# Two epilogue banks used in turn, the third layer normalised by ScalarE, a sixth row block turned by VectorE

**Profile.** How to read it: one execution, slowest core, us unless ns; L and a number is a source line. 1 busy time by engine, 2 the same in 40 slices (tenths; PEclk the granted TensorE clock), 3 DMA queues, 4 the chain that set the end, 5 groups by cost and what they waited for, 6 DMA issues and landing times.

```text
span 1123.7 us, 12766 instructions
## 1 busy us (share of the span) xinstructions
PE 1104.3 (98%) x5080; PEld 917.2 (82%) x5080; DVE 789.8 (70%) x1033; ACT 675.9 (60%) x670; POOL 0.7 (0%) x6
## 2 busy tenths in 40 slices
PE   5999999999999999999999999999999999999998
PEld 4778888888888888888888878888888888888887
DVE  7998766565565543799986698775557666549986
ACT  7885765666566665666666557664344443437663
POOL 0000000000000000000000000000000000000000
PEclk9999999999999999999999999999999999999999
DMA  9999798897798888878888896886555665547996
GB/s 373 389 365 357 281 342 317 316 322 289 286 343 321 327 305 331 316 263 300 307 311 323 296 332 246 321 332 231 203 193 213 230 208 205 206 169 311 348 353 223
DMA packets 56363, 328.71 MB, mean 293 GB/s; under 512 B 6256, under 2 KB 6512, under 8 KB 25072
## 3 DMA queue, kind: packets, MB, share of 16 engines
q1 hardware_dynamic: 56304, 327.90, 79.4%
HBM read 325.78 MB, written 2.10 MB: 292 GB/s over the span
## 4 chain that ended last, share of the span: by engine, by line
PE 80%; DVE 12%; DMA 4%; ACT 3%; issue 2%; SPq 0%; DVEq 0%; ACTq 0%
PE acc L855 25%; PE acc L851 25%; PE acc L852 25%; DVE a_low L616 6%; PE z L798 4%; DVE kept L707 2%; ACT a_high L537 2%; DMA adj_row<-adj_rows 2%; DMA raw<-adj_blocks 1%; ACT u L572 1%; DVE g_low L718 1%; DVE stats L658 1%; DVE u L681 0%; DVE y L627 0%; DVE t L724 0%
## 5 line engine op out<-in xcount | busy, mean ns | idle before, releaser
L616 DVE TENSOR_TENSOR a_low<-raw,a_high 128x2048 fp32r<-128x2048 f32 x244 | 557.2, 2289 | 245.5 <-ACT a_high L537 244.5
L537 ACT ACTIVATE a_high<-raw 128x2048 fp32r<-128x2048 f32 x244 | 466.4, 1914 | 297.8 <-PE acc L855 273.3
L851 PE MATMUL acc<-a_high,g_high 128*128 128x512 f32 x1532 | 602.4, 393 | 12.3 <-DVE g_low L718 12.3
L855 PE MATMUL acc<-a_low,g_high 128*128 128x512 f32 x1532 | 598.2, 390 | 1.6 <-DVE a_low L616 1.6
L852 PE MATMUL acc<-a_high,g_low 128*128 128x512 f32 x1532 | 597.3, 390 | 0.0
L851 PEld LDWEIGHTS acc<-a_high,g_high 128*128 128x128 f32 x1532 | 288.5, 188 | 69.8 <-DVE g_low L718 12.3
L855 PEld LDWEIGHTS acc<-a_low,g_high 128*128 128x128 f32 x1532 | 288.1, 188 | 65.3 <-DVE a_low L616 5.3
L852 PEld LDWEIGHTS acc<-a_high,g_low 128*128 128x128 f32 x1532 | 288.4, 188 | 58.1
L544 ACT ACTIVATE adj_row<-adj_row 128x1024 f32<-128x1024 f32 x128 | 134.4, 1050 | 49.7 <-DMA adj_row<-adj_rows 48.9
L798 PEld LDWEIGHTS z<-w,y 128*128 128x128 f32 x380 | 49.0, 191 | 8.5 <-issue 2.9
L798 PE MATMUL z<-w,y 128*128 128x128 f32 x380 | 50.7, 276 | 2.4 <-DVE t L724 1.2
(11 more groups left out here) (45 smaller groups left out, 159.1 us busy)
## 6 DMA issues: line engine op xcount, KB each, us to landing
raw<-adj_blocks SPq DMA_DIRECT2D x244, 1024.0 KB, 6.4
adj_row<-adj_rows SPq DMA_DIRECT2D x128, 512.0 KB, 6.7
x<-x_t SPq DMA_DIRECT2D x8, 256.0 KB, 6.9
out_t<-x SPq DMA_DIRECT2D x7, 256.0 KB, 6.6
w<-weights SPq DMA_DIRECT2D x1, 448.0 KB, 7.2
b<-biases SPq DMA_DIRECT2D x1, 256.0 KB, 8.5
out_t<-x SPq DMA_DIRECT2D x2, 128.0 KB, 1.7
```

The lines of the kernel that those rows point to most:

```text
L537: nc.scalar.activation(a_high[:, l % SPLIT_SLOTS, :], raw[:, l % RAW_SLOTS, :], ACT.Copy).then_inc(high_split, 1)
L616: nc.vector.tensor_tensor(a_low[:, l % SPLIT_SLOTS, :], raw[:, l % RAW_SLOTS, :], a_high[:, l % SPLIT_SLOTS, :].bitcast(F32), ALU.subtract ...
L851: nc.tensor.matmul(out, g_high[p % 2][:, g_at], high, start=first and k == 0, stop=False)
L855: step = nc.tensor.matmul(out, g_high[p % 2][:, g_at], low, start=False, stop=last and k == KT - 1)
```

**Old kernel.**

| | before |
|---|---|
| median of 3 runs | 1,128.39 us (1,127.14 to 1,130.73) |
| profiled execution's own time | 1,125.5 us |
| its span | 1,123.7 us |
| TensorE matmul busy | 1,104.3 us (98%) |
| VectorE busy | 789.8 us (70%) |
| ScalarE busy | 675.9 us (60%) |
| bytes moved by DMA | 328.71 MB, mean 293 GB/s |
| granted TensorE clock | 1.0 in nearly all slices |

**Computes.**

```python
h = relu(layernorm(x)); x = x + relu(adj @ (h @ W) + bias)            # layer 0: one product
h = relu(layernorm(x))
x = x + relu(adj @ (relu(adj @ (h @ W1) + b1) @ W2) + b2)             # layer 1: two products
h = relu(layernorm(x))                                                # layer 2: two products
t1 = adj @ h; t2 = 2 * (adj @ t1) - h
x = x + h @ K0 + t1 @ K1 + t2 @ K2 + bias
h = relu(layernorm(x)); x = x + (adj @ h) / rowsum(adj) @ W3          # layer 3: one product
```

**Patch.** The banks `z` and `turned` become `z[:, 2, :]`, and each of TensorE's epilogue steps (post, post_kept, transpose) takes the bank that the one before it did not, so it waits for the readers of the step two back. Behind product 2 ScalarE normalises with scale and shift, as at the start (VectorE computes `scale`), and the separate rectification of `kept` by ScalarE is gone: ScalarE's normalisation there is followed by the turn directly. `SPREAD` grows from five row blocks to six. In the list scheduler TensorE's ordinary epilogue steps (not those of the last row block of products 0 to 4) are held to be ready one tile, 681 ns, later.

```diff
@@ -120,27 +120,27 @@
         ("normalize", "DVE", 1300, "deviation"), ("high", "ACT", 620, "normalize"), ("low", "DVE", 690, "high")]
 FRONT = [("evacuate", "ANY", 690, None), ("post", "PE", 900, "evacuate")]
 TURNS = [f"turn{a}" for a in range(P // SQUARE)]
-KEEP = [*((turn, "DVE", 1000, "normalize") for turn in TURNS), ("keep", "ACT", 620, TURNS[-1]),
-        ("post_kept", "PE", 900, "keep"),
+
+SCALED = [*NORM[1:3], ("scale", "DVE", 320, "deviation"), ("normalize", "ACT", 1540, "scale"), *NORM[4:]]
+KEEP = [*((turn, "DVE", 1000, "normalize") for turn in TURNS), ("post_kept", "PE", 900, TURNS[-1]),
         ("add_kept", "DVE", 1380, "post_kept")]
 BIAS = [("bias", "DVE", 690, "post"), ("residual", "DVE", 690, "bias")]
-SPREAD = {(3, row_at(3, i)) for i in range(1, BLOCKS - 2)}
+SPREAD = {(3, row_at(3, i)) for i in range(1, BLOCKS - 1)}
 SPREAD_STEPS = [FRONT[0], *((turn, "DVE", 1000, "evacuate") for turn in TURNS), ("high", "ACT", 620, TURNS[-1]),
                 ("low", "DVE", 690, "high"), FRONT[1], ("add", "DVE", 690, "post")]
 FOLLOW = {
-    START: [("stats", "DVE", 880, None), *NORM[1:3], ("scale", "DVE", 320, "deviation"),
-            ("normalize", "ACT", 1540, "scale"), *NORM[4:]],
+    START: [("stats", "DVE", 880, None), *SCALED],
     0: FRONT + BIAS + NORM,
     1: FRONT + [BIAS[0], ("high", "ACT", 620, "bias"), ("low", "DVE", 690, "high")],
-    2: FRONT + BIAS + NORM + KEEP,
+    2: FRONT + BIAS + NORM[:1] + SCALED + KEEP,
     3: [FRONT[0], ("transpose", "PE", 440, "evacuate"), ("high", "ACT", 620, "transpose"),
         ("low", "DVE", 690, "high"), ("post", "PE", 900, "transpose"), ("add", "DVE", 690, "post")],
     4: FRONT + [("add", "DVE", 690, "post"), ("stats", "DVE", 880, "add"), *NORM[1:]],
     5: FRONT + [("divide", "DVE", 1380, "post")],
 }
 QUARTER, LOAD, HIGH, LOW, SAVE, DEGREE, DEGREE_LOAD, LATENCY = 681, 2900, 1920, 2290, 590, 1260, 1900, 150
-SHARED = {"z": {"post", "post_kept"}, "turned": {"transpose"}}
-RELEASE = {"z": {"bias", "add", "divide", "add_kept"}, "turned": {"low"}}
+
+TAKES = {"post": {"bias", "add", "divide"}, "post_kept": {"add_kept"}, "transpose": {"low"}}
 LATER, PATIENCE = 50000, 400
 DEGREE_FIRST, DEGREE_EVERY = 36, 2.45
 
@@ -148,6 +148,15 @@
 
 URGENT = {(p, row_at(p, BLOCKS - 1)) for p in range(PRODUCTS - 1)}
 PROMPT = {"evacuate", "bias", "residual", "add", *(step for step, *_ in NORM)}
+
+
+def latency(key):
+
+
+    step = key[0]
+    if step in ("tile", "load", "x", "small", "degree_load"):
+        return 0
+    return LATENCY + (QUARTER if step in TAKES and key[1:] not in URGENT else 0)
 
 
 def engine_orders():
@@ -252,7 +261,7 @@
     left = {key: len(before) for key, before in waits.items()}
     came = {}
     free = {"PE": 0.0, "ACT": 0.0, "DVE": 0.0, "DMA": 0.0}
-    held = {"z": None, "turned": None}
+    z_users, z_read = [], set()
     t_users, t_read = [], set()
     orders = {e: [] for e in free}
     tile = 0
@@ -260,24 +269,22 @@
         best = None
         for key, when in ready.items():
             e, step = engine[key], key[0]
-            if any(step in SHARED[what] and held[what] for what in held):
+            if step in TAKES and len(z_users) > 1 and z_users[-2] not in z_read:
                 continue
             if step in ("bias", "add_kept") and len(t_users) > 1 and t_users[-2] not in t_read:
                 continue
-            start = max(free[e], when + (0 if step in ("tile", "load", "x", "small", "degree_load") else LATENCY))
+            start = max(free[e], when + latency(key))
             rank = (start - (PATIENCE if key[1:] in URGENT and step in PROMPT else 0), -1 if e == "PE" and step != "tile" else due[key])
             if best is None or rank < best[0]:
                 best = rank, key
         _, key = best
         e, step = engine[key], key[0]
-        start = max(free[e], ready[key] + (0 if step in ("tile", "load", "x", "small", "degree_load") else LATENCY))
+        start = max(free[e], ready[key] + latency(key))
         free[e] = start + cost[key]
         end = free[e] + (2000 if e == "DMA" else 0)
-        for what in held:
-            if step in SHARED[what]:
-                held[what] = key
-            if step in RELEASE[what] and held[what] and held[what][1:] == key[1:]:
-                held[what] = None
+        if step in TAKES:
+            z_users.append(key)
+        z_read |= {(user, *key[1:]) for user in TAKES if step in TAKES[user]}
         if step in ("bias", "add_kept"):
             t_users.append(key)
         if step in ("residual", "add_kept") or step == "low" and key[1] == 1:
@@ -342,8 +349,7 @@
         inverse = sbuf("inverse", [P, TILES])
 
         acc = psum("acc", [P, ACCS, ROWS])
-        z = psum("z", [P, ROWS])
-        turned = psum("turned", [P, ROWS])
+        z = psum("z", [P, 2, ROWS])
 
         raw_loaded = [semaphore(f"raw_loaded{i}") for i in range(RAW_SLOTS)]
         row_loaded = [semaphore(f"row_loaded{i}") for i in range(DEGREE_SLOTS)]
@@ -419,6 +424,18 @@
             else:
                 engine.wait_ge(y_copied, PLACE["ACT"]["evacuate", p, r])
 
+        RSTD_ORDER = [entry[1:] for entry in ORDER["DVE"] if entry[1] in ("scale", "normalize")]
+
+        def rstd_count(step, p, r):
+
+            return RSTD_ORDER.index((step, p, r)) + 1
+
+        def kept_count(p, r):
+
+            return len(TURNS) * KEPT_ORDER.index((p, r)) + len(TURNS)
+
+        KEPT_ORDER = [(p, r) for _, step, p, r in ORDER["DVE"] if step == TURNS[-1] and p == 2]
+
         def spread_count(p, r):
 
             return len(TURNS) * (PLACE["DVE"][TURNS[-1], p, r] - BLOCKS)
@@ -437,8 +454,11 @@
             q, row = ENDED[ENDED.index((p, r)) - n]
             return (q, row) if q != START else None
 
-        Z_ORDER = [(step, p, r) for _, step, p, r in ORDER["PE"] if step in ("post", "post_kept")]
-        TURNED_ORDER = [(p, r) for _, step, p, r in ORDER["PE"] if step == "transpose"]
+        Z_ORDER = [(step, p, r) for _, step, p, r in ORDER["PE"]]
+        assert set(TAKES) == {step for step, *_ in Z_ORDER} and Z_ORDER[-1] == ("post", *FINAL)
+
+        def z_of(step, p, r):
+            return z[:, Z_ORDER.index((step, p, r)) % 2, :]
 
         T_ORDER = [(step, p, r) for _, step, p, r in ORDER["DVE"] if step in ("bias", "add_kept")]
 
@@ -463,13 +483,20 @@
             else:
                 engine.wait_ge(x_ready, PLACE["DVE"]["residual", q, row])
 
-        def wait_z_free(engine, step, p, r):
+        def final_z(p, r, s):
+
+            k = Z_ORDER.index(("post", p, r)) + ((p, r) == FINAL and s >= 2)
+            return z[:, k % 2, :]
+
+        def wait_z_free(engine, step, p, r, n=2):
 
             k = Z_ORDER.index((step, p, r))
-            if k == 0:
+            if k < n:
                 return
-            last, q, row = Z_ORDER[k - 1]
-            if last == "post_kept":
+            last, q, row = Z_ORDER[k - n]
+            if last == "transpose":
+                engine.wait_ge(g_ready, PLACE["DVE"]["low", q, row])
+            elif last == "post_kept":
                 engine.wait_ge(kept_biased, PLACE["DVE"]["add_kept", q, row])
             elif q in (0, 1, 2):
                 engine.wait_ge(biased, PLACE["DVE"]["bias", q, row])
@@ -583,21 +610,17 @@
                     step = nc.scalar.activation(out, spread[:], ACT.Copy)
                 elif p == 3:
                     act.wait_ge(transposed, PLACE["PE"]["transpose", p, r])
-                    step = nc.scalar.activation(out, turned[:], ACT.Copy)
+                    step = nc.scalar.activation(out, z_of("transpose", p, r), ACT.Copy)
                 else:
-                    if p == START:
+                    if p in (START, 2):
                         act.wait_ge(x_normalized, PLACE["ACT"]["normalize", p, r])
                     else:
                         act.wait_ge(normalized, PLACE["DVE"]["normalize", p, r])
                     step = nc.scalar.activation(out, u[:, parity(p, r), :], ACT.Relu)
                 step.then_inc(g_high_ready, 1)
 
-            def keep(p, r):
-                act.wait_ge(kept_turned, len(TURNS) * PLACE["ACT"]["keep", p, r])
-                nc.scalar.activation(kept[:], kept[:], ACT.Relu).then_inc(kept_ready, 1)
-
             steps = dict(split_high=split_high, degree=degree, evacuate=evacuate, save=save,
-                         deviation=deviation, normalize=normalize, high=high, keep=keep)
+                         deviation=deviation, normalize=normalize, high=high)
             for _, step, p, r in ORDER["ACT"]:
                 steps[step](p, r)
 
@@ -668,7 +691,7 @@
                 k = parity(p, r)
                 dve.wait_ge(std_ready, PLACE["ACT"]["deviation", p, r])
                 nc.vector.reciprocal(rstd[:, k, :], std[:, k, :]).then_inc(rstd_ready, 1)
-                dve.wait_ge(rstd_ready, PLACE["DVE"]["scale", p, r])
+                dve.wait_ge(rstd_ready, rstd_count("scale", p, r))
```

(39 more changed lines are left out.)

**Forecast.** TensorE was taken to bound the kernel, its matmuls back to back for 1,104 of 1,123.7 us. Gains of 2.5 + 0.8 + 0.4 = 3.7 us, less 1.5 us, gave 1,128.4 - 2.2 = 1,126.2 us, 8 in 10 between 1,121.5 and 1,130.5.

**Outcome.** The edit hardly moved the run time (-0.3%).

The kernel after takes 1,124.83 us (median of 11 runs, 1,122.44 to 1,127.12); the kernel before, run beside it, 1,128.39 us (11 runs, 1,125.83 to 1,130.73). The ratio is 0.997 with a 95% interval of 0.9961 to 0.9979: 3.4 us less, between 2.4 and 4.4.

A forecast was written before the change was run, and what follows sets the result against it.

The forecast's parts named there:

- Bank waits: TensorE's post-products waiting for the single bank z to be read, 2.3 us, and a kept product, 0.2 us: 2.5 us gone.
- Waits for `a_low`: TensorE's 1.6 us of waits for a_low: perhaps half, 0.8 us, goes as VectorE is unloaded by about 1 us each.
- Transposes: One block turned by VectorE instead takes 0.44 us of transposing from TensorE, counted as 0.4 us in the sum.
- New short waits: On TensorE, 1.5 us taken back from the gain, because every engine's order is computed anew.
- The way to slower: Normalisation queues behind ScalarE's splits, a third-layer row block comes late, TensorE stands some 5 us: 1,132 us; slower given 0.15.

**Why the prediction was right, and which of its terms were not.**

The main cause of the 3.4 us is that TensorE no longer stands still for VectorE's reads of the one result bank. With one bank a small product of TensorE had to wait until VectorE had read the result of the one before; by the starts of the matmuls this cost 3.85 us. The second bank removes these waits by itself: with the two banks alone, and the order of work of every engine left as it was, the kernel ran at 0.997 of the time before (0.9959 to 0.998), which is the ratio of the whole change. Between the first and the last ordinary small product with a weight it took 3.04 us less, and the whole change 3.85 us less for the same matmuls. The second bank is not the only way, though: with it taken away from the finished kernel the ratio was still 0.9972 (0.9961 to 0.9982).

- Forecast: 1,126.2 us (bank waits, `a_low` waits and a transpose gone, less 1.5 us of new short waits), in a range of 1,121.5 to 1,130.5, most likely within 0.3%. Measured: 1,124.8 us, a ratio of 0.997, on the very bound of 0.3%. The direction was right, and so was the main step, the waits for the bank. The gain was half as large again as the 2.2 us forecast, and that it came no further off is in part luck: one term was 2.0 us too small and another 0.8 us too large.
- Bank waits, put at 2.5 us from the recorded waits of TensorE. This term was too small. The starts of the matmuls show that reads of the bank cost 3.85 us before, and a late evacuated block (`y`) another 0.70 us, 4.55 us in all, as matmul records overlap and hide up to 0.16 us of each gap. With the banks alone 1.54 us are lost: 0.64 us at a place where the bank cost 1.16 us before and where `y` comes late as well, 0.33 us behind another late `y`, and a new 0.57 us behind ScalarE's rectification.
- Waits for `a_low` (the low part of an `adj` block), of which 0.8 us were to go because VectorE has less to do. This step failed. VectorE has less to do from 480 us on, but past 100 us the trace of before shows no such wait at all. They stand in the first 100 us and were 1.6 us before and 3.6 us after; most of that is no effect of the change either, as the kernel with the banks alone, whose order of work is that of before, had 3.3 us.
- Transposes, 0.4 us: one of three on TensorE is gone. Each takes 0.36 us of TensorE's time by the starts of the matmuls around it (0.44 us is the cost in the scheduler's table). What it is worth was not measured by itself.
- ScalarE's normalisation as a way to the bank waits: the prediction did not have it. Alone it brought 0 to 2.0 us (1.5 us by the trace). Likely VectorE, with less to do, reads the single bank sooner; but the order is computed anew with it, and no run parts the two. With the sixth block and the later place beside it, still on one bank, it brought 3.2 us (2.0 to 4.4), though normalisation and later place taken alone sum to 0.1 us (1.0 less and 0.9 more). So the parts must not be added: two banks alone are worth 3.4 us, all the other parts together 3.2 us, and everything at once 3.4 us.
- New short waits, for which 1.5 us were taken back. About right. Past 100 us TensorE's small products and transposes still lose 1.2 us, where they lost 4.55 us before, and the first matmul of product 3 loses 0.3 us; ahead of the first small product stands a new wait of 0.41 us for `a_low`. The later place alone changed the time by between -0.2 and +2.0 us.
- The way to slower, a row block of the third layer that comes late and stops TensorE for 5 us, did not happen: past 100 us no recorded wait of TensorE is over 0.3 us. A small form of it did: the first matmul of product 3 starts 0.15 us behind VectorE's `g_low`, 0.3 us late. The 1,132 us given for this way do not follow from 5 us on top of 1,126.2; that would be 1,131.2.

Open: what the later place and the sixth block are worth. In the finished kernel the later place shortens the stretch by 1.0 us, by the runs its worth cannot be told from nothing, and alone it brought no gain. The sixth block turned by VectorE was not tried alone, nor was it taken away alone, so no run tells whether it or the later place lets ScalarE's normalisation do without a second bank.

**What to carry to other kernels.**

Where an engine looks busy because its records overlap, measure a stall from start to start against the undisturbed pace, not by the wait view: here it was 4.55 us against 2.5. A reader and a writer that share one buffer can be parted by a second buffer or by a faster reader; both can take the same stall, so price them together. The second buffer did it here with the order of the work left alone; a lighter load on the reader did most of it only together with other parts. A loss found in one trace is not yet an effect of the change: the small product behind product 0's last row block lost 0.77 us in the kernel with the later place alone and nothing in the finished kernel, which has the same order of work there, as the degree rows landed 1.4 us sooner. And count the work between two marks before you compare the time between them: one tile more between them hid 0.68 us here.

**What was not expected of the hardware.**

The first landing of a large block of `adj` moved by 1.7 us between executions of kernels with the same order of work (the first split at 7.40 and 9.09 us, the first matmul at 12.28 and 13.98 us). That is half of the effect studied here, and a late landing of this kind (first matmul at 14.10 us) made the faster kernel's profiled span the longer one, 1,124.0 against 1,123.7 us. Medians of many runs, or a stretch that begins behind the start, are needed for changes of this size.

A switch from the small products back to the accumulating ones has a price of its own: the first accumulating matmul behind a post-product is followed by the next after 0.31 us instead of 0.227 (567.88 and 568.20 us in the kernel before), in all kernels and at every epilogue step.
